# Routed expert jobs in pairs: a 128- or 112-channel part by itself, the rests of both jobs in two row tiles

## What was changed

The 176 channels of a routed job are split as 128 and 48 (even job) or 112 and 64 (odd job). Steps are taken two at a time: at the start of each pair of steps the jobs s-4 and s-3 come down together: one call of each at 128 or 112 rows, then the rest of the even job in rows 0 to 47 and that of the odd one in rows 64 to 127. The odd job's rest of the down weights is loaded by a DMA of its own for each pair (64 rows). Tokens are transposed one step earlier. The rows of a job are brought six jobs ahead and no longer wait for the scatter; the token numbers are copied out of them. One packed word of expert numbers per four jobs is read in place of two.

```diff
-FH = FE // 2
+TOKENS = 8
+FIRST, FROM = 112, FE - 128
-ROWS_AHEAD = 8
+ROWS_AHEAD = 6
...
+                    for k, (at, end) in enumerate(((0, FIRST), (FROM, FE))):
+                        sp.dma_start(keep.w_down[0:end - at, group, k, :],
+                                     w.down_e[group, at:end, :].rearrange("e p n -> p e n")).then_inc(weights_in[b // 2 - 2], 16)
...
             if not shared(s):
-                return [(s % 2 * FE + k * FH, FH) for k in range(2)]
+                return [(s % 2 * FE, P), (s % 2 * FE + FROM, P)]
...
-                    sp.wait_ge(added[n % 2], 16 * ((n - ROWS_AHEAD) // 2 + 1))
+                    sp.wait_ge(x_turned, turns(ROUTED + n - ROWS_AHEAD))
+                    sp.wait_ge(weight_step, 2 * (n - ROWS_AHEAD) + 1)
...
+                if n % 2:
+                    if n >= ROWS_AHEAD:
+                        sp.wait_ge(down_done, ROUTED + n - ROWS_AHEAD + 1)
+                    row = sp.value_load(keep.rest_rows[0:1, n // 2:n // 2 + 1], min_val=0, max_val=(EXPERTS - 1) * FE + FIRST)
+                    sp.dma_start(rest_down[FIRST - FROM:P, n // 2 % (ROWS_AHEAD // 2), :],
+                                 w.down_e.rearrange("e f n -> (e f) n")[bass.ds(row, FE - FIRST), :]).then_inc(rows_in[n % 4], 16)
...
             def load_experts(quad):
-                for which in range(2):
-                    word = pe.value_load(keep.job_experts[0:1, which, quad:quad + 1], min_val=0, max_val=PACK ** 4 - 1)
...
+                word = pe.value_load(keep.job_experts[0:1, quad:quad + 1], min_val=0, max_val=PACK ** 4 - 1)
...
+            def rest(s):
+                return (0, slice(0, FROM)) if s % 2 == 0 else (1, slice(FIRST - FROM, P))
...
+            def pair_comes_down(s):
+                for job in (s, s + 1):
+                    pe.wait_ge(h_t_ready, job + 1)
+                    pe.wait_ge(y_read, result_of(job) - 1)
+                    part, of = (1, slice(0, P)) if job % 2 == 0 else (0, slice(0, FIRST))
+                    pe.matmul(ps_y[result_of(job) % 2][:, 0:D].unsqueeze(1), h_t[of, job % 2, part, :],
+                              keep.w_down[of, expert(job), part, :], start=True, stop=False)
+                for job in (s, s + 1):
+                    part, of = rest(job)
+                    pe.matmul(ps_y[result_of(job) % 2][:, 0:D].unsqueeze(1), h_t[of, job % 2, part, :],
+                              rest_weights(job, slice(0, D)), start=False, stop=True).then_inc(down_done, 1)
...
+                if ROUTED + 2 <= s < LATE + SHARED + 2:
+                    if (s - ROUTED) % 2 == 0:
+                        if s == ROUTED + 2:
+                            come_down(s - 3)
+                        else:
+                            pair_comes_down(s - 4)
+                        for step in (s, s + 1):
+                            turn_hidden(step - 2)
+                            for job in turned_in(step):
+                                turn_tokens(job)
+                            if step == LATE + SHARED + 1:
+                                come_down(LATE)
+                            gate_up(step)
+                    continue
```

More of the change, by code:

```diff
@@ L41 @@
 PACK = 1 << PACK_BITS
-QUADS = (ROUTED_JOBS + 3 + 3) // 4
+QUADS = ROUTED_JOBS // 4
 def after(eng, sem, count):
@@ L1183, in _ @@
                     group = slice((b // 2 - 2) * GROUP_E, (b // 2 - 1) * GROUP_E)
-                    for k in range(2):
-                        sp.dma_start(keep.w_down[:, group, k, :],
-                                     w.down_e[group, k * FH:(k + 1) * FH, :].rearrange("e p n -> p e n")).then_inc(weights_in[b // 2 - 2], 16)
+                    for k, (at, end) in enumerate(((0, FIRST), (FROM, FE))):
+                        sp.dma_start(keep.w_down[0:end - at, group, k, :],
+                                     w.down_e[group, at:end, :].rearrange("e p n -> p e n")).then_inc(weights_in[b // 2 - 2], 16)
         @block.tensor
@@ L1617, in layer1_experts @@
         rows = sb("rows", [P, ROWS_AHEAD, ROW])
+        rest_down = sb("rest_down", [P, ROWS_AHEAD // 2, D])
+        token_of = sb("token_of", [P, TOKENS, 1], U32)
         x_t = sb("x_t", [P, 2, KE, P])
@@ L1628, in layer1_experts @@
         passed = scratch[0:EXPERTS, P:3 * P].rearrange("p (a n) -> p a n", a=2)
-        experts = scratch[0:1, 4 * P:4 * P + (QUADS + 2) * 4].rearrange("p (q k) -> p q k", k=4)
-        packed = scratch[0:1, 6 * P:6 * P + 2 * QUADS].rearrange("p (w q) -> p w q", w=2)
+        experts = scratch[0:1, 4 * P:4 * P + ROUTED_JOBS]
+        packed = scratch[0:1, 6 * P:6 * P + QUADS]
         r, last = keep.route, NB - 1
@@ L1643, in layer1_experts @@
         weight_step, x_done, out_done = sem("weight_step"), sem("x_done"), sem("out_done")
-        scratch_made, table_step = sem("scratch_made"), sem("table_step")
-        TABLE = 23
+        table_step = sem("table_step")
+        TABLE = 21
         block = ctx.enter_context(nc.Block())
@@ L1682, in last_of, with turned_in, came_in @@
             return LATE + SHARED * (t - EARLY_BATCHES - ROUTED_JOBS) - 1
+        def turned_in(s):
+            jobs = [s] if s < ROUTED else [s, s + 1] if s == ROUTED else [s + 1]
+            return [job for job in jobs if turns_itself(job)]
         def parts_of(s):
             if not shared(s):
-                return [(s % 2 * FE + k * FH, FH) for k in range(2)]
+                return [(s % 2 * FE, P), (s % 2 * FE + FROM, P)]
             return [(0, HEAD)] if expert_of(s) == 0 else [(HEAD + k * P, P) for k in range(2)]
         h_flat = h[:, :, :].rearrange("p s f -> p (s f)")
+        def came_in(n):
+            return 32 if n % 2 else 16
         def turn_bank(t):
@@ L1706, in _ @@
                 if n >= ROWS_AHEAD:
-                    sp.wait_ge(added[n % 2], 16 * ((n - ROWS_AHEAD) // 2 + 1))
+                    sp.wait_ge(x_turned, turns(ROUTED + n - ROWS_AHEAD))
+                    sp.wait_ge(weight_step, 2 * (n - ROWS_AHEAD) + 1)
                 if n >= 4:
-                    sp.wait_ge(rows_in[n % 4], 16 * (n // 4))
+                    sp.wait_ge(rows_in[n % 4], came_in(n % 4) * (n // 4))
                 sp.dma_start(rows[:, n % ROWS_AHEAD, :], keep.rows[bass.ds(row, P), :]).then_inc(rows_in[n % 4], 16)
+                if n % 2:
[4 more added lines that the diff above has]
+                                 w.down_e.rearrange("e f n -> (e f) n")[bass.ds(row, FE - FIRST), :]).then_inc(rows_in[n % 4], 16)
             for a in range(2):
@@ L1732, in load_experts @@
             def load_experts(quad):
-                for which in range(2):
-                    word = pe.value_load(keep.job_experts[0:1, which, quad:quad + 1], min_val=0, max_val=PACK ** 4 - 1)
[L1735 to L1739, removed]
-                if shared(s):
-                    return keep.shared_gu[:, expert_of(s):expert_of(s) + 1, k, :]
-                return keep.w_gu[:, bass.ds(job_experts[0, s % 4], 1), k, :]
@@ L1744, in down_weights @@
[L1744 to L1747, removed]
+                word = pe.value_load(keep.job_experts[0:1, quad:quad + 1], min_val=0, max_val=PACK ** 4 - 1)
+                for k in range(4):
+                    e = (word >> (k * PACK_BITS)) & (PACK - 1)
+                    job_experts[quad % 2, k] = e.with_bounds(min_val=0, max_val=EXPERTS - 1)
@@ new lines, in expert, with turn_tokens @@
+            def expert(s):
+                n = s - ROUTED
+                return bass.ds(job_experts[n // 4 % 2, n % 4], 1)
+            def turn_tokens(s):
+                t = turns(s)
+                if shared(s):
+                    pe.wait_ge(xs_ready, batch_of(s) + 1)
+                    tokens = xs[:, batch_of(s) % 2]
+                else:
+                    n = s - ROUTED
+                    pe.wait_ge(rows_in[n % 4], came_in(n % 4) * (n // 4 + 1))
+                    tokens = rows[:, n % ROWS_AHEAD]
+                after(pe, x_t_ready, t - 1 if t <= EARLY_BATCHES else t - 2)
+                for k in range(KE):
+                    mm = pe.transpose(turn_bank(t)[:, k * P:(k + 1) * P], tokens[:, k * P:(k + 1) * P], keep.identity[:, :])
+                mm.then_inc(x_turned, 1)
@@ new lines, in gate_up @@
+            def gate_up(s):
+                n = s - ROUTED
+                if 0 <= n < EXPERTS and n % GROUP_E == 0:
+                    pe.wait_ge(weights_in[n // GROUP_E], 16 * GROUP_E + 32)
+                if not shared(s) and n % 4 == 0:
+                    load_experts(n // 4)
+                pe.wait_ge(x_t_ready, turns(s))
+                after(pe, h_ready, s - 1)
+                for k in range(KE):
+                    weights = keep.shared_gu[:, expert_of(s):expert_of(s) + 1, k, :] if shared(s) else keep.w_gu[:, expert(s), k, :]
+                    mm = pe.matmul(ps_gu[s % 2][:, 0:2 * FE].unsqueeze(1), x_t[:, (turns(s) - 1) % 2, k, :], weights,
+                                   start=(k == 0), stop=(k == KE - 1))
+                mm.then_inc(gu_ready, 1)
```

(95 more changed lines are left out.)

## The computation

```python
T, D, F, E, C = 2048, 256, 176, 32, 768
scores = softmax(x2d @ wg_router.T)
topk_w, topk_idx = top_k(scores, 6)          # then normalised
...
xe = zeros((E, C, D)).at[flat_idx, safe_pos].add(x_rep)
g = einsum('ecd,edf->ecf', xe, w_gate)       # F = 176
u = einsum('ecd,edf->ecf', xe, w_up)
ye = einsum('ecf,efd->ecd', silu(g) * u, w_down)
y = sum(ye[flat_idx, safe_pos] * vmask * topk_w)
return y + (silu(x2d @ ws_gate) * (x2d @ ws_up)) @ ws_down
```

## Baseline

| what | before |
|---|---|
| time, median of 3 runs | 1354.0 us (1351.18 to 1354.6) |
| the profiled execution's own time | 1348.11 us |
| its span | 1346.2 us |
| TensorE matmul busy in the span | 1218.7 us, 91% |
| TensorE weight load busy | 771.1 us, 57% |
| VectorE, ScalarE, GpSimd busy | 824.9, 634.9, 623.6 us |
| TensorE busy from 1100 to 1200 us | 99.37 us |
| DMA share from 1100 to 1200 us, of 16 engines | 0.64, 107 GB/s |
| granted TensorE clock there | 1.00 |

### Its profile

How to read it: one execution, slowest core, us unless ns; L and a number is a source line. 1 busy time by engine, 2 the same in 40 slices (tenths; PEclk the granted TensorE clock), 3 DMA queues, 4 the chain that set the end, 5 groups by cost and what they waited for, 6 DMA issues and landing times. The chain is left out here.

```text
span 1346.2 us, 25079 instructions
## 1 busy us (share of the span) xinstructions
PE 1218.7 (91%) x7096; PEld 771.1 (57%) x7096; DVE 824.9 (61%) x2200; ACT 634.9 (47%) x1768; POOL 623.6 (46%) x719
## 2 busy tenths in 40 slices
PE   2599999887899999999999999997999999999998
PEld 1234344333466656666566666665777777777775
DVE  6788888884566766676766676654534343333445
ACT  1156677665455555555554545443433333333332
POOL 4334444533332554455454454442336565656561
PEclk9999999989999999999999999999999999999999
DMA  8344454417995020202000000002946666666667
GB/s 309 91 105 117 112 120 110 106 39 223 351 354 170 30 65 21 72 30 64 29 30 29 26 30 23 24 26 94 340 75 106 107 108 104 110 105 108 106 94 203
DMA packets 140842, 146.91 MB, mean 109 GB/s; under 512 B 13544, under 2 KB 132936, under 8 KB 140456
## 3 DMA queue, kind: packets, MB, share of 16 engines
q1 hardware_dynamic: 116648, 114.74, 29.8%
q0 software_dynamic: 24064, 30.57, 13.6%
HBM read 68.70 MB, written 76.16 MB: 108 GB/s over the span
## 5 line engine op out<-in xcount | busy, mean ns | idle before, releaser
L1985 POOL DMA_INDIRECT token_sums<-h_results,h_rows x128 | 197.0, 1539 | 159.1 <-DVE h_results L1964 108.0
L607 ACT ACTIVATE probs<-ps_prob 128x512 f32<-128x512 f32 x256 | 147.8, 597 | 79.0 <-PE ps_prob L302 76.7
L492 DVE TENSOR_REDUCE top<-ps_score 128x2 f32<-128x512 f32 x256 | 168.9, 681 | 17.4 <-PE ps_score L302 15.3
L1813 PE MATMUL h_ps_gu<-w_gu,h_x_t 128*128 x512 | 172.9, 460 | 0.1
L1826 ACT ACTIVATE h_act_gate<-h_ps_gu 128x176 f32<-128x176 f32 x160 | 50.7, 317 | 252.7 <-PE h_ps_gu L1813 252.7
L1947 DVE TENSOR_TENSOR h_h<-h_ps_gu,h_act_gate 128x176 f32<-128x176 f32 x160 | 54.7, 342 | 150.9 <-ACT h_act_gate L1826 144.3
L1803 PE MATMUL h_ps_y<-w_down,h_h_t 88*128 x512 | 134.5, 385 | 0.0
L1215 PE MATMUL g_ps_proj<-w_q,g_x_t 128*128 128x512 f32 x256 | 121.6, 597 | 9.6 <-ACT g_values L1536 9.6
L1277 PE MATMUL g_ps_x<-w_o,g_out_t 128*128 128x256 f32 x512 | 121.3, 380 | 0.9 <-ACT g_out_t L1556 0.9
L302 PE MATMUL ps_score<-k_stack,q_stack 48*128 48x256 bf16 x512 | 95.6, 293 | 25.5 <-DVE top L492 15.7
L1071 POOL DMA_INDIRECT expert_rows<-r_xn,r_send_row x96 | 99.6, 1037 | 37.7 <-issue 24.4
(11 more groups left out here) (253 smaller groups left out, 2519.2 us busy)
## 6 DMA issues: line engine op xcount, KB each, us to landing
expert_rows<-empty SPq DMA_DIRECT2D x3, 6800.0 KB, 25.5
h_rows<-expert_rows SPq DMA_DIRECT2D x128, 136.0 KB, 2.6
stack_scratch<-parts SPq DMA_DIRECT2D x192, 64.0 KB, 2.1
w_gu<-in_d_gu SPq DMA_DIRECT2D x32, 352.0 KB
q_stack<-stack_scratch SPq DMA_DIRECT2D x32, 192.0 KB, 3.3
k_stack<-stack_scratch SPq DMA_DIRECT2D x32, 192.0 KB, 4.3
expert_rows<-empty SPq DMA_DIRECT2D x1, 5848.0 KB, 43.2
w_down<-in_d_down SPq DMA_DIRECT2D x8, 704.0 KB
```

Of the source, the lines that this page charges most:

```text
L492: dve.tensor_reduce(top[:, b % 2, half, j, 2 * couple:2 * couple + 2], ps_score[j][:, :].rearrange("p (k n) -> p k n", k=2), AX, ALU.max). ...
L607: act.activation(probs[:, couple % 2, half, j], ps_prob[j][:, :].rearrange("p (k n) -> p k n", k=2), ACT.Exp, scale=float(HD0) ** -0.5).th ...
L1813: mm = pe.matmul(ps_gu[s % 2][:, 0:2 * FE].unsqueeze(1), x_t[:, (turns(s) - 1) % 2, k, :], up_weights(s, k), start=(k == 0), stop=(k == KE ...
L1985: pool.indirect_dma_start(keep.sums[n % 2][:, :], bass.IndirectOffsetOnAxis(ap=rows[:, n % ROWS_AHEAD, :].bitcast(U32)[:, ROW_TOKEN:ROW_TO ...
```

## On the chip

Change in run time: -0.84%.

The changed kernel takes 1340.35 us (median of 5 runs, 1336.51 to 1345.68); the kernel before takes 1352.17 us (5 runs beside them). The ratio is 0.9916, with a 95% interval of 0.9891 to 0.994: faster by 11.8 us. The profiled execution took 1339.58 us (span 1337.8), against 1348.11 us (span 1346.2) before, so the two traces hold 8.4 us of the difference: the profiled execution of the kernel before was faster than each of its five timed runs (1349.3 us at the lowest).

A forecast was written before the change was run, and what follows sets the result against it. The prediction took TensorE to bound the routed stage. It summed 1354.0 - 13.8 (rests overlapping) - 1 (one word read) + 2 (scatters) = 1341 us, between 1330 and 1354, with faster at 0.74.

The forecast's parts named there:

- the routed stage is bound by TensorE: Routed stage: TensorE busy 99.3 of the 100 us from 1100 on, the chain on it alone; a job costs 2.48 us.
- the rests side by side save one pass a pair, 13.8 us: Down products: only the middle two of four rest passes run together, three slots for four; 0.215 us a pair, 13.8 us.
- one word in place of two returns 1 us: Expert-number read on TensorE: one word per four jobs returns some of the read's 0.35 us, counted as 1 us.
- the scatters take off 2 us: Token scatters: a pair's results arrive together and each pair loads another 64 KB, costing 2 us of the gain.
- the forecast's bad case: Scatters land after some 5.3 us and their two-job chain sets the pace: 10 us longer, 1364 us; slower given 0.12.

## Afterwards

### Why the prediction was right in its number and wrong in its sum

The main cause of the gain is the read of the expert numbers. The kernel before read two packed words per four jobs, and every fourth step took some 2.83 us in place of 2.49; with one word no step is longer than the others. The kernel before with this change alone took 1346.3 us (ratio 0.9942), and the whole change, on the same chip, 1346.48 (0.9943).

- **That the routed stage is bound by TensorE: right, but after the change only just.** TensorE is busy for all of the 100 us from 1100 on, and a pair takes 4.89 us, against 5.15 before. But the chain of the scatters then needs 4.87 us for two jobs (a landing of 4.06 us in the mean, and 0.81 us until the next scatter starts), and in two of the last pairs TensorE waits 0.24 and 0.32 us for VectorE's results, which wait for scatters.
- **That the rests side by side save one pass a pair, 13.8 us: wrong in size and mechanism.** They ran in two rounds, not in three slots: the two rests' matmuls start within 0.01 us of each other in both passes. That saves 0.43 us a pair. But each change between full and half height exposes a weight load: the chain shows 0.63 us for two rounds in place of 0.43, and 0.37 for the transposes in place of 0.22. Net 0.08 to 0.09 us a pair, some 5 us over 64 pairs. The kernel with the pairs and no row tiles had pairs of 4.98 us and took 1343.4 us (0.9924), and with each rest behind its own large part it took 1388.5 us. The forecast had put the changes of height at nothing, and had priced a tile by its passes alone. The Trainium skill says in "TensorEngine Tiling (Array Packing)", Key Properties, that changing the tiling mode drains TensorE, and that tiles load and multiply in parallel. The trace agrees with both: a change costs 0.15 to 0.20 us, and the weight loads of the two rests start 0.01 us apart.
- **That one word in place of two returns 1 us: wrong, and the term that carried the result.** It returned all of the 0.35 us per four jobs, 32 x 0.35 = 11 us; with it alone the routed stage of the kernel before went from 330.0 to 318.5 us. The argument against it was that the read now stands behind short transposes and has less work to hide behind. It does not hold: there 60 of 63 intervals from pair to pair were 4.89 or 4.90 us, with a read in every second one, and with the read moved to where the old one stood 58 of 63 were.
- **That the scatters take off 2 us: wrong in place and size.** Their landing times didn't grow (median 4.0 us), and the forecast's bad case, a chain of scatters that sets the pace by landings of 5.3 us (1364 us), didn't come. But the forecast counted the landing alone as the chain's price; with the 0.81 us up to the next scatter the chain stood at the pair's pace at once. It slowed the routed stage little and put the cost behind it: the last scatter started 1.3 us behind the last routed down product before and 7.6 us after. VectorE then waited 6.2 us for the sums with a product of TensorE's behind that wait, TensorE idled 4.3 us, and its clock was at 0.50 for the next 5.7 us. From the first shared gate and up product to the end it is 41.2 us after and 33.9 before. With the additions begun two steps later it is 35.7 us in the trace, but the time, 1340.6 us on another chip (ratio 0.9912), shows no gain.
- **The sum.** The forecast was 13.8 + 1 - 2 = 12.8 us. The traces show about 5 + 11 = 16 us in the stage and 7.3 us given back, 8.4 us net; the medians give 11.8 on one chip and 7.3 on another. The forecast was right by luck: it had the rests some 8 us too high, the read 10 us too low and the loss by the scatters 5 us too small, and these errors partly cancel.

The lag needs both the pairs and their pace; the kernels beside show this, though none was made to test it. Pairs bring two results at once, whose scatters then start some 1.9 us apart. With pairs of 5.70 us (each rest behind its own large part) the odd job's scatter stayed 1.9 us behind, and the end was 34.6 us. With pairs of 4.98 us and no row tiles it stayed near 2.7 us for the first 25 pairs and went to 6.4 us, and the end was 39.2 us. With single jobs, two in 4.98 us, it was at 2.4 us at the end, and the end 33.9 us. What row tiles and the loads of the rests add to the lag (39.2 against 41.2 us) wasn't tried apart.

Whether pairs and row tiles bring anything beyond the one word stays open: 0.9942 and 0.9943 on one chip say no, and the interval is 2 us or more wide on either side.

### What to carry to other kernels

Look for the step that differs from its neighbours: one in four was 0.35 us longer, only in two transposes and the matmuls behind them, and that pointed at the register reads. Price a switch of row tiles by the changes of height and not only by the passes, and keep all work of one height together. Compare the new pace with the whole period of a chain beside it, here the landing of a scatter and the start of the next one: a chain as slow as the pace doesn't catch up after a delay. Check what waits for its last piece at the end of the stage, above all on an engine that serves the critical one in order.

### What the runs showed of the hardware

- Two register loads of 0.30 us each, with four numbers taken out of each word, cost 0.35 us of TensorE's time per four jobs; one of them costs nothing that shows, at any of the three places where it stood. Whether the load or the work on the numbers tips it wasn't tried.
- A change between matmuls of 128 (or 112) rows and of 48 (or 64) rows costs 0.15 to 0.20 us, and the weight load behind it isn't taken ahead: the load unit is idle for 0.33 us. 128 and 112 rows follow each other at no cost (0.87 us for four passes).
- Float32 products of two row tiles ran together in both passes, with starts 0.01 us apart. In "TensorE: Matmul & The Clock Gate", The mechanism, the Trainium skill gives about 4 ns between the starts of such tiles; the trace agrees within its 10 ns.
- A scatter that waited for the landing of an earlier one started 0.81 us behind it at the earliest, and landed 4.06 us after its start in the mean.
